# First loads, preparation and the seam between linear attention and attention, put in another order

### Which function is being tuned?

```python
x = x + layernorm(linear_attention(layernorm(x)))    # x is 2 x 1024 x 256, 16 heads of 16
x = x + layernorm(ffn(layernorm(x)))
# linear_attention: q = (xn wq' f1 + b1) * (xn wq' f2 + b2), k alike, v = xn wv';
#   chunks of 64 with a causal mask inside a chunk and a running sum of k'v between chunks;
#   o * rsqrt(mean(o*o) + eps) * norm_w over each head, then times wo'
# ffn: h = x + attention(rmsnorm(x))                 # causal, 32 query heads, 8 key heads of 64
#      h + moe(rmsnorm(h))                           # 8 experts, the best 2 for each token
```

### Which lines change?

x is loaded in four pieces (the first tile of each batch, and the rest) in place of one. The small weights go to ScalarE's queue, behind the first pieces of x and ahead of the rest; the four large weights are now first on the sync engine's queue. In the preparation TensorE transposes wv and wo before the small matmul, transposes the first normalised tile between the feature products, and waits for each feature weight singly. VectorE takes the statistics of the first tiles before all else, and those of the rest inside the first pair_step. In the last steps (s = TB, which is 8, and s = 9) the four first projection items and the first tile's scores, maxima, exponentials and half of its normalisation are put inside pair_step. The first items use the wide banks, and the loads of wo2 wait for the last output projection of the linear attention. Some buffers in the arena trade places.

```diff
-TURNS = FIRST_ITEMS + [x for t in range(TILES + 1)
+TURNS = [x for t in range(TILES + 1)
...
         def bank_of(what):
-            return shared[TURN_OF[what] % 3][:]
+            return shared[TURN_OF[what] % 3][:] if what in TURN_OF else wide[:, FIRST_ITEMS.index(what), :]
...
# sync: the nine loads of `small` are gone from its head
-            sp.wait_ge(S("rT_ready"), TB)
+            sp.wait_ge(S("ao_psum"), TB)
...
# gpsimd
+                    if s == 0:
+                        x_power(1)
-            x_power(1)
...
+            for s in range(TB + 2):
+                pair_step(s)
+                if s == TB - 1:
+                    gp.wait_ge(S("v_psum"), TB)
+                    nc.gpsimd.memset(causal, 0.0).then_inc(S("causal_ready"), 1)
...
+                if s == TB:
+                    gp.wait_ge(S("rstd_y"), TB - 1)
+                    double(0, 0)
+                    gp.wait_ge(S("k_doubled"), 1)
...
# scalar
-            act.dma_start(x_all[:], a["L0_attn_x"].rearrange("b (t p) d -> p (b t) d", p=P)).then_inc(S("x_loaded"), 16)
+            for b in range(BATCH):
+                act.dma_start(x_tiles[:, b, 0], x_v[:, b, 0]).then_inc(S("x_loaded"), 16)
+            for n, w in enumerate(("fq1", "fq2", "fk1", "fk2")):
+                act.dma_start(small[:, n * DK:(n + 1) * DK], a[f"L0_attn_{w}_w"].rearrange("e d -> d e"), allow_slow_non_contiguous=True).then_inc(S("small_loaded"), 16)
+            for n, w in enumerate(("fq1_b", "fq2_b", "fk1_b", "fk2_b", "norm_w")):
+                act.dma_start(small[:, 4 * DK + n:4 * DK + n + 1], a[f"L0_attn_{w}"].rearrange("(e o) -> e o", o=1)).then_inc(S("small_loaded"), 16)
+            for b in range(BATCH):
+                act.dma_start(x_tiles[:, b, 1:TB], x_v[:, b, 1:TB]).then_inc(S("rest_loaded"), 16)
+            act.wait_ge(S("constants_ready"), NCONST)
+            nc.scalar.activation(gmax[:, 0:1], eps[:], ACT.Sqrt).then_inc(S("table_loaded"), 1)
...
                     nc.scalar.copy(whole(xnT[:]), bank[3][:]).then_inc(S("xnT_ready"), 1)
+                    if s == 0:
+                        evacuate_features()
...
+                if s == TB + 1:
+                    for h in range(G):
+                        exponent(0, h)
...
+                if s == TB:
+                    nc.scalar.activation(gmax[:, 0:1], eps[:], ACT.Exp).then_inc(S("table_loaded"), 1)
+                    act.wait_ge(S("table_loaded"), 2)
+                    for item in FIRST_ITEMS:
+                        evacuate(item)
...
# vector
+            x_statistics(0, tiles_of(0), "x_loaded")
+            x_moments(0)
             v.wait_ge(S("constants_ready"), NCONST)
+            x_shift(0)
             v.wait_ge(S("small_psum"), 1)
...
                     variance(i, aos, "ao")
+                    if s == TB + 1:
+                        low_part(FIRST_ITEMS[3])
...
                     ins.then_inc(S("aon_ready"), 1)
+                if s == TB + 1:
+                    for h in range(G):
+                        maximum(0, h)
...
                                                    op0=ALU.add, op1=ALU.mult).then_inc(S("qT_ready"), 1)
+                    if s == 0:
+                        x_statistics(1, tiles_of(1)[0:TB - 1], "rest_loaded")
                 if back:
                     v.wait_ge(S("x1_ready"), i)
                     variance(i, xb, "x1")
+                if s == TB + 1:
+                    normalise(0, 0)
+                    normalise(0, 1)
...
                                                    op0=ALU.add, op1=ALU.mult).then_inc(S("kT_ready"), 1)
+                    if s == 0:
+                        x_statistics(1, tiles_of(1)[TB - 1:], "rest_loaded")
+                        x_moments(1)
...
                     ins.then_inc(S("y_ready"), 1)
+                if s == TB:
+                    low_part(FIRST_ITEMS[0])
                 if front:
                     mask(s, 0)
                     mask(s, 1)
+                    if s == 0:
+                        x_shift(1)
...
+                if s == TB:
+                    low_part(FIRST_ITEMS[1])
+                    low_part(FIRST_ITEMS[2])
...
# tensor
-            pe.wait_ge(S("small_loaded"), 16 * 9)
-            mm(bank[3][:, 0:4 * DK + 5], rep[:].rearrange("p h e -> p (h e)"), small[:], start=True, stop=True).then_inc(S("small_psum"), 1)
             pe.wait_ge(S("wnat_loaded"), 64)
-            pe.wait_ge(S("fdiag_ready"), 1)
-            pe.wait_ge(S("smallr_ready"), 1)
-            for w, to in ((2, bank[2]), (3, bank[3])):
+            for w, to in ((2, bank[1]), (3, bank[2])):
...
+            pe.wait_ge(S("small_loaded"), 16 * 9)
+            mm(bank[0][:, 0:4 * DK + 5], rep[:].rearrange("p h e -> p (h e)"), small[:], start=True, stop=True).then_inc(S("small_psum"), 1)
...
+            pe.wait_ge(S("fdiag_ready"), 1)
             for n in range(4):
+                if n == 2:
+                    turn_xn(0)
...
+                    if s == 0:
+                        pe.wait_ge(S("wfeat_ready"), n + 1)
...
+                if s == TB + 1:
+                    for h in range(G):
+                        score(0, h)
...
                     mm(bank[3][:], bd[:].rearrange("p h e -> p (h e)"), osq.rearrange("p k b c -> p (k b c)"), start=True, stop=True).then_inc(S("oms_psum"), 1)
+                if s == TB:
+                    pe.wait_ge(S("rT_ready"), TB // 2)
+                    for item in FIRST_ITEMS:
+                        project(item)
...
+                if what in FIRST_ITEMS:
+                    pe.wait_ge(S("sm_ready"), 4 * TB)
+                elif TURN_OF[what] < 3:
+                    pe.wait_ge(S("rT_ready"), TB)
...
+                if t == 0 and h == 3:
+                    pe.wait_ge(S("v2_ready"), 1)
```

More of the change, by code:

```diff
@@ L196, in stage1 @@
             return arena[:, at + i * n:at + (i + 1) * n]
-        xn = stage1(0).rearrange("p (b d) -> p b d", b=BATCH)
-        xnT = stage1(1).rearrange("p (k b c) -> p k b c", k=KB, b=BATCH)
+        xn = stage1(6).rearrange("p (b d) -> p b d", b=BATCH)
+        xnT = stage1(7).rearrange("p (k b c) -> p k b c", k=KB, b=BATCH)
         q1s = pair_tile(0)
@@ L205, in build @@
         kvt = pair_tile(7)
-        state = stage1(2).rearrange("p (k b c) -> p k b c", k=KB, b=BATCH)
+        state = stage1(5).rearrange("p (k b c) -> p k b c", k=KB, b=BATCH)
         osq = pair_tile(5)
@@ L217, in build @@
         rstds = {name: rstd[:, i] for i, name in enumerate(("ao", "x1", "y"))}
-        aon = stage1(5).rearrange("p (b d) -> p b d", b=BATCH)
-        rn = stage1(6).rearrange("p (b d) -> p b d", b=BATCH)
+        aon = stage1(0).rearrange("p (b d) -> p b d", b=BATCH)
+        rn = stage1(1).rearrange("p (b d) -> p b d", b=BATCH)
         ysum = sb("ysum", [P, BATCH])
-        junk = stage1(7).rearrange("p (b d) -> p b d", b=BATCH)
+        junk = stage1(2).rearrange("p (b d) -> p b d", b=BATCH)
         wq_g = sb("wq_g", [P, 2, KB, G * DH])
@@ L327, in _ @@
         def _(sp):
[L328 to L331, removed]
             for n, w in enumerate(("wq", "wk", "wv", "wo")):
@@ L473, in pair_step @@
                     power(s - 2, BATCH, rstds["y"], ves["y"], "ve_y", "rstd_y")
-            x_power(1)
-            for s in range(TB + 2):
-                pair_step(s)
             def double(n, half):
@@ L488, in double @@
                 nc.gpsimd.tensor_copy(klo[DH:P, cols], klo[0:DH, cols]).then_inc(S("k_doubled"), 1)
[L490 to L496, removed]
+            for s in range(TB + 2):
[3 more added lines that the diff above has]
+                    nc.gpsimd.memset(causal, 0.0).then_inc(S("causal_ready"), 1)
+                    gp.wait_ge(S("causal_ready"), 1)
+                    nc.gpsimd.affine_select(out=causal[:, SEQ - P:SEQ], in_=causal[:, SEQ - P:SEQ], compare_op=ALU.is_ge, fill=MASKED, base=0,
+                                            pattern=[[-1, P]], channel_multiplier=1).then_inc(S("causal_ready"), 1)
+                if s == TB:
+                    gp.wait_ge(S("rstd_y"), TB - 1)
+                    double(0, 0)
+                    gp.wait_ge(S("k_doubled"), 1)
             for n in range(NSEQ):
@@ L532, in _ @@
         def _(act):
-            act.dma_start(x_all[:], a["L0_attn_x"].rearrange("b (t p) d -> p (b t) d", p=P)).then_inc(S("x_loaded"), 16)
+            x_tiles = x_all[:].rearrange("p (b t) d -> p b t d", b=BATCH)
+            x_v = a["L0_attn_x"].rearrange("b (t p) d -> p b t d", p=P)
+            for b in range(BATCH):
[8 more added lines that the diff above has]
+            nc.scalar.activation(gmax[:, 0:1], eps[:], ACT.Sqrt).then_inc(S("table_loaded"), 1)
+            act.wait_ge(S("table_loaded"), 1)
+            act.wait_ge(S("wT_psum"), 1)
+            nc.scalar.copy(wvT, bank[1][:].rearrange("p (k d) -> p k d", k=KB)).then_inc(S("wT_ready"), 1)
             act.wait_ge(S("small_psum"), 1)
```

(100 more changed lines are left out.)

### Where does the old version spend its time?

One profiled execution on the slowest core, in us unless ns is written; L12 is line 12 of the kernel. 1 busy time (PEld: TensorE's weight loads), 2 busy tenths in 40 slices (PEclk: granted clock), 3 DMA queues, 4 the chain that ended last, 5 costly groups with the idle time before them and its releaser, 6 DMA issues.

```text
span 1845.5 us, 31643 instructions
## 1 busy us (share of the span) xinstructions
PE 1745.3 (95%) x12158; PEld 1388.8 (75%) x12158; DVE 1037.0 (56%) x2595; ACT 1061.6 (58%) x2377; POOL 208.0 (11%) x236
## 2 busy tenths in 40 slices
PE   5999699999999999999999999999958999999993
PEld 4777377777777777777777777777748999999993
DVE  3677586686686677676776776766752111111112
ACT  3444487787777777777877777777731222222223
POOL 2222100000000000000000000000002222222222
PEclk9999799999999999999999999999968999999997
DMA  3000100000000000000000000000034153113443
GB/s 86 2 2 2 46 1 10 1 1 10 1 1 9 1 1 9 1 1 9 1 1 9 1 1 1 1 1 23 1 135 163 28 159 91 24 28 91 146 106 97
DMA packets 46054, 60.19 MB, mean 33 GB/s; under 512 B 8944, under 2 KB 39536, under 8 KB 45936
## 3 DMA queue, kind: packets, MB, share of 16 engines
q1 hardware_dynamic: 36336, 46.16, 7.5%
q0 software_dynamic: 7536, 10.36, 3.4%
q10 hardware_dynamic: 2064, 2.10, 0.4%
HBM read 138.43 MB, written 11.40 MB: 81 GB/s over the span
## 4 chain that ended last, share of the span: by engine, by line
PE 93%; DVE 3%; ACT 1%; POOL 1%; DMA 1%; issue 0%; SPq 0%; POOLq 0%; DVEq 0%
PE wide L1388 15%; PE bank L1300 14%; PE bank L1288 14%; PE bank L1245 9%; PE wide L1277 9%; PE wide L1278 8%; PE bank L1397 7%; PE bank L1309 6%; PE bank L1108 3%; PE wide L1120 1%; PE bank L1190 1%; PE bank L1179 1%; PE bank L1133 1%; PE bank L1235 1%; PE wide L1349 1%; PE bank L1102 1%
## 5 line engine op out<-in xcount | busy, mean ns | idle before, releaser
L886 DVE CUSTOM_DVE_ANT_0 arena<-wide,arena 128x896 f32<-128x896 f32 (+7 forms) x512 | 383.1, 756 | 243.0 <-PE wide L1278 236.7
L655 ACT ACTIVATE arena<-arena,nmax 128x896 f32<-128x896 f32 (+7 forms) x512 | 399.1, 780 | 89.8 <-DVE nmax L886 87.6
L662 ACT COPY arena<-bank 128x512 f32<-128x512 f32 x576 | 311.7, 586 | 82.7 <-PE bank L1288 77.2
L1277 PE MATMUL wide<-khi,qhl 128*128 128x512 f32 (+3 forms) x768 | 344.4, 450 | 1.7 <-DVE qhl L879 1.7
L1288 PE MATMUL bank<-ident,arena 128*128 128x128 f32 x2304 | 309.5, 274 | 2.5 <-DVE arena L894 1.2
L1388 PEld LDWEIGHTS wide<-wo,arena 128*128 128x128 f32 x2496 | 284.8, 192 | 3.1 <-issue 1.1
L1388 PE MATMUL wide<-wo,arena 128*128 128x128 f32 x2496 | 285.1, 275 | 0.9 <-ACT wo L710 0.9
L1288 PEld LDWEIGHTS bank<-ident,arena 128*128 128x128 f32 x2304 | 260.0, 141 | 29.3 <-issue 14.1
L1300 PE MATMUL bank<-arena,vt 128*64 128x256 f32 x2304 | 277.0, 385 | 0.0
L894 DVE TENSOR_SCALAR arena<-arena,rinv 128x896 f32<-128x896 f32 (+7 forms) x512 | 258.2, 525 | 9.1
L1049 DVE TENSOR_TENSOR wo<-wide,wo 128x512 f32<-128x512 f32 x78 | 53.9, 692 | 365.7 <-PE wide L1388 365.7
(11 more groups left out here) (221 smaller groups left out, 1576.4 us busy)
## 6 DMA issues: line engine op xcount, KB each, us to landing
arena<-in_L_ffn_w SPq DMA_DIRECT2D x117, 1024.0 KB
x_all<-in_L_attn_x ACTq DMA_DIRECT2D x1, 2048.0 KB, 9.9
wq_g<-in_L_ffn_wq SPq DMA_DIRECT2D x8, 256.0 KB, 3.0
wo<-in_L_ffn_wo SPq DMA_DIRECT2D x16, 128.0 KB, 3.0
hbuf<-acc SPq DMA_DIRECT2D x2, 1024.0 KB, 4.5
tbuf<-rT_all SPq DMA_DIRECT2D x4, 512.0 KB, 3.0
acc<-hbuf SPq DMA_DIRECT2D x4, 512.0 KB, 5.8
out<-x_all SPq DMA_DIRECT2D x8, 256.0 KB, 2.1
```

The lines of the kernel that those rows point to most:

```text
L655: nc.scalar.activation(probs[t % 2][:, h, 0:w], probs[t % 2][:, h, 0:w], ACT.Exp, bias=nmax[:, t % 2, h:h + 1], scale=-1.0, accum_out=rsum ...
L662: nc.scalar.copy(pT[t % 2][m], bank_of((t, m))).then_inc(S("pT_ready"), 1)
L886: nc.vector.tensor_tensor_reduce(out=probs[t % 2][:, h, 0:w], in0=score_bank(t, h)[:, 0:w], in1=causal[:, SEQ - w:SEQ], scale=-1.0, scalar ...
L1277: mm(dst, q, khi[:, lo:lo + cols], start=True, stop=False)
```

### How long did it take before?

| | |
|---|---|
| median of 3 runs | 1847.69 us (1846.94 to 1847.88) |
| the profiled execution | 1847.24 us, span 1845.5 us |
| TensorE matmuls busy | 1745.3 us, 95% |
| ScalarE busy | 1061.6 us, 58% |
| VectorE busy | 1037.0 us, 56% |
| GpSimd busy | 208.0 us, 11% |
| the chain that ended last | PE 93%, DVE 3%, ACT 1%, POOL 1%, DMA 1% |

### What happened to the run time?

Faster: a run takes 0.82% less time than it did.

The changed kernel took 1833.13 us (median of 4 runs, 1832.25 to 1835.03) against 1847.79 us before: a ratio of 0.9918, 95% interval 0.9906 to 0.9931, 14.7 us less. On a second chip it took 1832.18 us (5 runs, 1831.33 to 1834.22) against 1848.02 us: 0.9917 (0.9903 to 0.9930), 15.8 us less.

What follows compares the result with a forecast made beforehand. The prediction took TensorE, busy for 95% of the span, to bound the kernel. It summed 1847.7 - 7 (start) - 11 (seam) = 1829.7 us, and predicted 1830 us, between 1824 and 1837.

Steps and rivals of the forecast that it cites:

- both terms of the sum: Two gains taken off 1847.7 us: 7 us at the start, 11 us at the seam between linear attention and attention.
- The microsecond for the clock: At the seam: perhaps 1 us more than the 10.4 us gain, since the clock has fewer gaps.
- the 1.5 us for the landing: At the start: about 1.5 us more gained if the small weights arrive earlier without x beside them.
- the same term: The start: 6.9 us gained, about 1.5 more if small weights land earlier, about 1.5 lost before first masks; taken as 7.
- the forecast 18.1: At the start: first step's feature matmuls begin at 18.1 us instead of 25.00, 6.9 us gained.
- The loss before the first masks: At the start: half of the 4.66 us of statistics and their means stand before the first masks, about 1.5 us lost.
- The forecast's way to the other side: Inserted work delays VectorE and ScalarE over 11 us in the last two steps, small loads some 8 later: about 1852; slower 0.03.
- Its own terms: In the slower case: small loads arriving some 8 us later, and VectorE and ScalarE held up by over 11 us.

Runs made afterwards that it cites:

- the start alone: Only the loads, preparation and statistics of the change, the seam as before, against the kernel before: 1841.28 us, ratio 0.9963.

### Why was the prediction right, and where it was off?

The prediction was 1830 us, in a range of 1824 to 1837; the kernel took 1833.1 us, and 1832.2 on a second chip. The main cause of the measured gain is that the first projections and the scores of the first attention tile left the critical path at the seam between the linear attention and the attention. TensorE had waited 5.94 us for reciprocals, and then for the whole chain of the last step, before it began them. After the change the next projection starts 0.98 us after the last copy of the normalised result begins, where it started 11.24 us after it, and with this part alone the kernel took 1838.2 us, 9.8 us less. The second cause is the earlier start of the linear attention: with that part alone it took 1841.3 us, 6.7 us less. Together they gave 14.7 us on one chip and 15.8 on another, where 18 had been forecast; both terms of the sum were too large by about 1 us.

Point by point:

- Right: that TensorE bounds the rest and that its work stays. The lead of 15.9 us at the first accumulation of the attention is 15.9 us at the last, 1116 us later.
- Right: that the drain of the linear attention, its last steps, keeps its length though work is put into them. It grew by 0.26 us; the prediction allowed half a microsecond. The maxima and exponentials of the first tile do lie under the addition and the variances of the last step.
- Mis-sized: the seam was put at 10.4 us and 1 more for a clock with fewer gaps, 11 us. The trace gives 11.24 - 0.98 = 10.3 us from the last copy to the next projection, less the 0.26 of the drain: 10.0 us. The microsecond for the clock did not come: TensorE still waits in the chain of the last step (1.48 us busy from 190 to 200 us), the granted clock is 0.50 there, and the projection behind it took 3.75 us against 3.44, which took back 0.3 us of the lead (16.2 us where it begins, 15.9 at the first accumulation). The clock was better only before the drain, where the moved projections ran at full speed. Of the 10.3 us the four projections carry 8.6 and the first tile's scores 1.7, since with only the first tile's scores and what follows from them put back behind the drain, the next projection came 1.7 us later and the kernel took 1833.3 us.
- Mis-sized: the start was put at 7 us, as 6.9, plus 1.5 for small weights that land earlier, minus 1.5 for statistics in front of the first masks. It is 6.2 us at the head means in the trace, and 6.7 us by the medians with the start alone; as the old preparation itself differed by 1.05 us between two traces, the size is known to about 1 us. The step that failed is the 1.5 us for the landing: the small matmul began at 10.80 us, before it was 10.73. The small loads stood behind the first tiles of x on ScalarE's queue; the last one was issued 0.6 us later (its issue ends at 6.05 in place of 5.44) and landed 5.1 us after its issue in place of 5.6, so the two cancel. With the small loads ahead of x they landed over 1 us earlier and nothing was gained (1833.8 us), because the statistics of x then held VectorE up. The order of all the loads still matters: with them as before and only the new order kept, the kernel took 1837.6 us, and the features began 3.8 us later.
- Mis-sized in the same term: the first step's feature matmuls began at 19.27 and not at the forecast 18.1, 5.7 us earlier than before and not 6.9. The first sixteen feature products took 3.78 us and the four transposes 1.06, where the kernel before took 0.63 for the same transposes. It was made up by something that the forecast had not counted, so by luck: the 32 feature matmuls then took 7.07 us in place of 8.66, which had been partly at the lower clock (0.81 from 25 to 33 us). The loss before the first masks was there: they began 2.24 us behind the start of the scores they read, before 1.22, so 1.0 us and not 1.5. Together 5.7 + 1.6 - 1.0 = 6.3 us.
- Missed: the forecast took it that all the rest keeps its time. At the start of the experts the clock came back later in the first profile: 9.58 us for the first 64 matmuls against 7.41, and 502.2 us from the last accumulation to the end against 500.4. The same program, run again, took 7.41 and 500.3. So it is not a cost that the changed program always has, but a place where an execution may lose 2 us.
- The forecast's way to the other side did not come: the small matmul began 0.07 us later than before and not some 8 us, and the drain grew by 0.26 us and not by over 11. Its own terms on top of 1829.7 us, 8 and 11, add up to 1848.7 us, so its 1852 was 3 us more than they give.

The Trainium skill, "TensorE: Matmul & The Clock Gate", Part 1, says that how many matmuls run slow at the start varies from run to run of one kernel. The two traces of the changed kernel show the same kind of difference at a later place, behind a stretch at the lower clock, with 9.58 and 7.41 us for the same 64 matmuls. "DMA: Bandwidth & Descriptors", in the section on queues, rings and completion order, also in the Trainium skill, says that the sync engine and ScalarE each have one ring on each of the same 16 DMA engines. The small loads, moved to ScalarE's queue beside the large weights, are in keeping with it but do not show it: the last one took 5.1 us to land, where it took 5.6 on the sync engine's queue.

What stays open: whether the 2 us at the experts' start come equally often before and after the change. They stand in two of six traces with the new seam and in neither of two with the old one. The kernel before also reached 1850.07 us among 9 runs of median 1848.02, but no trace shows such an execution. No run tried the statistics of x at another place, so the 1.0 us ahead of the first masks is read from the trace and not tested.

### What carries over to other kernels?

At a seam between two stages, look for the engine that bounds the second one and ask which of its first work needs only early results: here half the sequence sufficed for four projections, and with them moved into a wait of 5.94 us the path was 8.6 us shorter. Check with a trace that the chain which drains the first stage keeps its length, since its engines work in order; the low parts, maxima and normalisations inserted on VectorE cost 0.26 us here. When a load is put on another queue, count what stands ahead of it there, and what its consumer's engine does first; in one experiment the small weights were there over 1 us earlier, and nothing was gained. And take the same place from more than one trace before a difference of 1 us is believed: with the preparation unchanged the features began at 25.00 in one trace and at 25.87 in another.

### What did the runs show that was not expected?

- The clock can drop within the linear attention. In the changed kernel TensorE waits 2.5 us for the first masks; in three of six traces with the new preparation the granted clock then fell to 0.50 for some 3 us, which cost 1.5 us (7.96 against 6.50 us from the first masks to the second step's features), and in three it did not. Neither of the two traces with the old preparation had it after the first masks, where TensorE waits 1.48 us. So the statistics that now stand ahead of the first masks made that wait 1.0 us longer, and the dip was seen only behind the longer wait. That the longer wait is its cause is not shown, since three traces with it have no dip.
- In the first 20 us the column of the granted clock reads 1.00, but the durations do not agree: in the changed kernel the first sixteen feature products took 0.236 us each (3.78 / 16) and the last sixteen 0.143 (2.28 / 16). The column alone would hide it; whether the clock was lower there is not shown.
- A load of 64 bytes took 5.1 us from issue to landing in this view of the changed kernel (KB each, median us to landing), beside 1 MB of weights on the other queue:

```profile
arena<-in_L_attn_wo SPq DMA_DIRECT2D x1, 256.0 KB, 5.4
...
small<-in_L_attn_norm_w ACTq DMA_DIRECT2D x1, 0.1 KB, 5.1
```
